# Causal attention heads: maxima rows by three two-partition DMAs, their split on GpSimd, expert weights fetched later, and another fixed order of TensorE

### Which function is being tuned?

```python
att = softmax(where(causal, q @ k.T / sqrt(8), -inf))   # q, k: (2, 16, 1024, 8)
y = (att @ v).transpose(0, 2, 1, 3).reshape(2, 1024, 128)
x = x + y @ Wc
```

### What does the change do?

Per group, the six DMAs of one partition each become three of two partitions (the same part for both halves), and each is issued as soon as its part is ready rather than after the whole split. VectorE keeps only the negation that takes the maxima out of PSUM; the four operations of the split run on GpSimd, in the plan's order with the copies of the values. The expert weights are asked for at the first E of group 7 rather than of group 2. `A_ORDER` is another string with the same number of units of each kind. In it the first E of groups 0 to 7 stands 5, 20, 22, 22, 22, 22, 22 and 14 places behind the group's T; before, it stood 5, 18, 11, 11, 13, 11, 13 and 8 places behind.

```diff
-A_ORDER = ("SSSSSSSSSSSSSSSSSSSSTSSSSEESESWESESWESESWESESWESESWESEEWSEEWTESEWSESBEEWSEEWSEEWWSESBEEWSESWESESEWSE"
-           "SWESESEEWSEEWSEEWWSEEBTEESWESEEWSESWESWESBESEWSESWESWESESWESESWESEEWSEEWESEWSESTEEWESEBESSEWEWSESWES"
-           "BESEWESEWSESWESWESEWESEWESEEWWSESBESEWTEESWEEWSSWSBEESESWESESEWSESWESESWESESWESEEWSEEWESEWSESTEEWESE"
-           "BESSEWEWSESWESBESEWESEWSESWESWESEWESEWESEEWWSESBESEWTEESWEEWSSWSBEESESWESESEWSESWESESWESESWESEEWSEEW"
-           "ESEWSEETEEBEEWWEEEWWEEEBWEEWEWEEWEEWEEWEEEWEWEEEBEWEWWWB")
+A_ORDER = ("SSSSSSSSSSSSSSSSSSSSTSSSSEESESWESESWESESWESESWESESWESEEWSEEWTESEWSESWESEBESEWEWSESWESBESWESESEWSESWE"
+           "SESWESESEEWSEEWTESESWWESBESEWESEWEWSEEWSESBESWESESWESESEWSESWESESEEWSEEWTESESWWESBESEWESEWEWSEEWSESB"
+           "ESWESESWESESEWSESWESESEEWSEEWTESESWWESBESEWESEWEWSEEWSESBESWESESWESESEWSESWESESEEWSEEWTESESWWESBESEW"
+           "ESEWEWSEEWSESBESWESESWESESEWSESWESESEEWSEEWTESESWWESBESEWESEWEWSEEWSESBESWESESWESESEWSESWESESEEWSEEW"
+           "TEEEWEWEEEWEWEEWEWBEEEWBEWEEWEEWEEWEEEWEEWEWEEEWEBEEWWWB")
...
-        MAX_IN = 16 * 2 * A_MAXROWS
+        MAX_IN = 16 * A_MAXROWS
...
-                    sp.wait_ge(max_split, 4 * (grp + 1))
                     slot = (grp // A_PER_SEQ) * (A_HEADS // 2) + 2 * (grp % A_PER_SEQ)
-                    for half in range(2):
-                        for part in range(A_MAXROWS):
-                            at = half * A_SIDE + A_ROWS + part
-                            sp.dma_start(qa[at:at + 1, slot:slot + 2, :].rearrange("p s t -> p (s t)"),
-                                         max_parts[16 * half:16 * half + 16, grp % 2, part, :]).then_inc(max_rows[grp % 2], 16)
+                    for part in range(A_MAXROWS):
+                        sp.wait_ge(max_split, 4 * grp + (1, 3, 4)[part])
+                        sp.dma_start(qa[A_ROWS + part::A_SIDE, slot:slot + 2, :].rearrange("p s t -> p (s t)"),
+                                     max_parts[:, grp % 2, part, :]).then_inc(max_rows[grp % 2], 16)
...
-                for grp in range(A_GROUPS):
+                def values(grp):
                     if grp >= 2:
                         pool.wait_ge(pv_done, STEPS * (grp - 1))
                     tile, head = SEQ_TILES * (grp // A_PER_SEQ), A_GROUP * (grp % A_PER_SEQ)
                     pool.tensor_copy(v_pad[:, grp % 2, :, :, 0:A_HEAD],
                                      v[:, tile:tile + SEQ_TILES, head:head + A_GROUP, :]).then_inc(v_ready, 1)
+
+                def split(grp, use):
+                    if grp >= 2:
+                        pool.wait_ge(max_rows[grp % 2], MAX_IN * (grp // 2))
+                    pool.wait_ge(side_free, use + 1)
+                    pool.tensor_copy(max_parts[:, grp % 2, 0, :], neg_max[:]).then_inc(max_split, 1)
...
+                values(0)
+                values(1)
+                for item in A_PLAN:
+                    kind, grp, n = item
+                    if kind == "T":
+                        split(grp, A_SIDE_USE[item])
+                    elif kind == "B" and n == 1 and grp + 2 < A_GROUPS:
+                        values(grp + 2)
...
-                        if n == 0 and grp == 2:
+                        if n == 0 and grp == A_GROUPS - 1:
                             act.dma_start(g.moe_w1[:], d["L0_ffn_W1"].rearrange("e c f -> c e f")).then_inc(g.moe_in, 16)
                             act.dma_start(g.moe_w2[:], d["L0_ffn_W2"].rearrange("e (k p) c -> p e k c", p=P)).then_inc(g.moe_in, 16)
...
                 def split(grp, use):
                     dve.wait_ge(side_ready, use + 1)
-                    if grp >= 2:
-                        dve.wait_ge(max_rows[grp % 2], MAX_IN * (grp // 2))
+                    if grp:
+                        dve.wait_ge(max_split, 4 * grp)
                     dve.tensor_scalar(neg_max[:], side[0:MROWS, 0:P], -1.0, None, ALU.mult).then_inc(side_free, 1)
-                    dve.wait_ge(side_free, use + 1)
-                    dve.tensor_copy(max_parts[:, grp % 2, 0, :], neg_max[:]).then_inc(max_split, 1)
...
```

More of the change, by code:

```diff
@@ L499, in _ @@
                                      v[:, tile:tile + SEQ_TILES, head:head + A_GROUP, :]).then_inc(v_ready, 1)
+                def split(grp, use):
[3 more added lines that the diff above has]
+                    pool.tensor_copy(max_parts[:, grp % 2, 0, :], neg_max[:]).then_inc(max_split, 1)
+                    pool.wait_ge(max_split, 4 * grp + 1)
+                    pool.tensor_tensor(max_rest[:], neg_max[:], max_parts[:, grp % 2, 0, :], ALU.subtract).then_inc(max_split, 1)
+                    pool.wait_ge(max_split, 4 * grp + 2)
+                    pool.tensor_copy(max_parts[:, grp % 2, 1, :], max_rest[:]).then_inc(max_split, 1)
+                    pool.wait_ge(max_split, 4 * grp + 3)
+                    pool.tensor_tensor(max_parts[:, grp % 2, 2, :], max_rest[:], max_parts[:, grp % 2, 1, :],
+                                       ALU.subtract).then_inc(max_split, 1)
+                values(0)
[6 more added lines that the diff above has]
+                        values(grp + 2)
             @block.tensor
```

### What does the profiler show before the change?

The page is one execution under the profiler, slowest core; times in us unless marked ns, Lnnn a source line. Parts: engine busy times, 40 slices in busy tenths (PEclk is TensorE's granted clock), DMA queues, the critical chain, the costliest instruction groups (busy, mean ns, idle before and its releaser), DMA issues. The chain is left out here.

```text
span 1280.9 us, 22666 instructions
## 1 busy us (share of the span) xinstructions
PE 1011.3 (79%) x8430; PEld 657.5 (51%) x8430; DVE 741.9 (58%) x1158; ACT 610.3 (48%) x871; POOL 248.5 (19%) x279
## 2 busy tenths in 40 slices
PE   6457788788879999997838755748886986688878
PEld 4222333332457777776527753337774542477635
DVE  3687677776141111113566846768865757778665
ACT  2305666565634434443667533625553445355533
POOL 0000000000000000000006921166641012666320
PEclk8758989898869999999768978969998998699989
DMA  4421150000000000000000002012220021122201
GB/s 132 136 62 35 55 121 27 2 3 2 2 2 1 0 0 0 1 0 13 5 0 0 0 5 79 19 38 80 69 82 1 1 70 39 31 83 67 67 1 34
DMA packets 34339, 43.62 MB, mean 34 GB/s; under 512 B 11102, under 2 KB 20190, under 8 KB 34014
## 3 DMA queue, kind: packets, MB, share of 16 engines
q1 hardware_dynamic: 32196, 38.57, 10.5%
q10 hardware_dynamic: 2080, 4.19, 1.3%
HBM read 21.31 MB, written 4.19 MB: 20 GB/s over the span
## 5 line engine op out<-in xcount | busy, mean ns | idle before, releaser
L612 ACT ACTIVATE hd_probs<-hd_ring 128x1024 f32<-128x1024 f32 (+1 forms) x192 | 147.4, 811 | 117.1 <-PE hd_ring L537 77.8
L819 PEld LDWEIGHTS moe_ps<-early_moe_w,moe_hidden 128*128 128x128 f32 x1024 | 133.2, 192 | 57.6 <-issue 57.1
L863 ACT ACTIVATE moe_hidden<-moe_ps,moe_b 128x512 f32<-128x512 f32 x128 | 87.9, 687 | 129.7 <-PE moe_ps L808 129.7
L907 DVE SCALAR_TENSOR_TENSOR all_x<-moe_ps,moe_weight,all_x 128x128 f32 x128 | 36.0, 344 | 186.5 <-PE moe_ps L819 186.5
L630 DVE TENSOR_REDUCE hd_block_max<-hd_ring 128x2 f32<-128x1024 f32 x96 | 115.5, 1220 | 33.0 <-PE hd_ring L515 23.3
L819 PE MATMUL moe_ps<-early_moe_w,moe_hidden 128*128 128x128 f32 x1024 | 133.7, 275 | 0.0
L808 PE MATMUL moe_ps<-moe_xT,early_moe_w 128*128 x256 | 132.0, 603 | 0.0
L515 PE MATMUL hd_ring<-att_ka,att_qa 48*128 48x512 bf16 (+3 forms) x384 | 69.8, 378 | 36.1 <-PEq L57 17.7
L537 PE MATMUL hd_ring<-att_qa,att_ka 51*128 51x512 bf16 (+3 forms) x384 | 66.0, 360 | 28.4 <-DMA att_qa<-hd_max_parts 21.3
L1660 PE MATMUL lq_ps<-lq_wqkv,lq_hs 128*128 128x512 f32 x192 | 84.8, 603 | 3.6 <-POOL lq_hs L1638 3.6
L562 PE MATMUL hd_ot<-hd_probs,hd_v_pad 128*32 128x512 f32 (+3 forms) x768 | 87.2, 537 | 0.0
(11 more groups left out here) (320 smaller groups left out, 2144.1 us busy)
## 6 DMA issues: line engine op xcount, KB each, us to landing
lw_v_before<-la_v SPq DMA_DIRECT2D x64, 130.0 KB, 2.3
lw_v_now<-la_v SPq DMA_DIRECT2D x32, 260.0 KB, 2.4
att_parts<-prj_parts SPq DMA_DIRECT2D x24, 128.0 KB, 2.4
att_qa<-att_parts SPq DMA_DIRECT2D x96, 32.0 KB
early_moe_w<-L_ffn_W ACTq DMA_DIRECT2D x1, 2048.0 KB
la_turn<-c_local_turn SPq DMA_DIRECT2D x2, 1024.0 KB, 6.2
att_ka<-att_parts SPq DMA_DIRECT2D x16, 96.0 KB
lq_wqkv<-L_ffn_wqkv SPq DMA_DIRECT2D x6, 256.0 KB
```

What stands on the lines that cost most here:

```text
L612: act.activation(probs[:, n // 2 % A_PROBS, :, p, 0:w], ring[:, buf, :, 0:w], ACT.Exp).then_inc(free[buf], 1)
L819: mm = pe.matmul(ps[:, EO + e % 2, tl * P:(tl + 1) * P], hidden[:, k % 4, tl * P:(tl + 1) * P], g.moe_w2[:, e, c, :], start=(c == 0 and tl ...
L863: act.activation(hidden[:, k % 4, :], ps[:, k % 4, :], ACT.Gelu_apprx_tanh, bias=b1[:, e, c:c + 1]).then_inc(gelu_done[k % 4], 1)
```

### What were the times without the change?

| what | value |
|---|---|
| median of 3 runs | 1280.48 us (1279.72 to 1282.49) |
| the profiled execution | 1282.66 us, span 1280.9 us, granted clock 0.891 |
| PE, DVE, ACT, POOL busy | 1011.3, 741.9, 610.3, 248.5 us |
| exponent matmuls (L537), first and last start | 98.0 and 342.6 us |
| turns of the maxima (L578), first and last start | 89.5 and 316.3 us |
| expert weights (L605, L606), issued | 154.7 and 155.4 us |
| first expert matmul (L808), start | 372.0 us |

### What did the forecast say?

TensorE was taken to set the pace in the causal heads, its remaining time going into waits. The terms -19 - 2 - 1.5 + 4.5 + 1.5 summed to about -16.5 us, giving 1264 us, range 1254 to 1276.

### Faster or slower?

Run time went down by 2.6%.

The changed kernel takes 1248.37 us (median; 1244.22 to 1250.86) against 1281.49 us. The ratio is 0.9737, with a 95% interval of 0.9701 to 0.9773, so it is faster by some 33 us. The forecast was 1264 us, with a range of 1254 to 1276. The way was right and the size half of what was measured.

What follows compares the result with a forecast made beforehand.

Steps and rivals of the forecast that it cites:

- The waits would lose 19 us of 21.3: Causal heads: 19 of TensorE's 21.3 us of waits for the maxima's rows would go; group 0 keeps about 1 us.
- The clock would give 1 to 2 us: TensorE's clock, 0.83 and 0.85 in head stretches with these waits, may give back 1 or 2 us.
- 4 to 5 us would come back as waits for the ring of three PSUM buffers: Heads: work competing for three ring buffers brings back 3 to 6 us of waits for VectorE and ScalarE, summed as +4.5.
- 1 to 2 us would come back in the last group: Last group of the heads: more exponents left without scores beside them, costing 1 to 2 us, summed as +1.5.
- VectorE's four operations, 8 us in all, would free the ring by about 2 us: Heads, 8 groups: VectorE loses four operations of 0.2 to 0.3 us each, 8 us in all, freeing perhaps 2 us.
- The late weights would free the rows of group 2: The 6.7 us row landing falls where expert weights move; moved to the last group, they start after the rows landed.
- The strongest way to a slower kernel: Weights hold up the last group's rows or first expert matmul, and the order meets the ring badly: 1286 us; slower 0.07.

### Why the prediction had the way right and the size wrong

The main cause of the gain is that the waits of TensorE for the maxima's rows are gone, 21.3 us before and 1.4 us after, and that a wait of that kind costs more than its length. With seven idle waits of 3.1 us (21.4 us in all) put into the changed kernel, it took 1281.27 us, against 1248.37 us without them and 1281.49 us before the change. With spare matmuls run inside the same waits it took 1265.71 us. Some 15 us thus belong to the clock behind the waits, and the rest to the waits themselves: some 17 us by the medians, 20 us by the ratios to the old kernel, which was timed anew beside each series of runs.

The same test on the old kernel did not show the price in its time. With spare matmuls put into its waits for the rows it took 1277.72 us, a ratio of 0.9991 (0.9958 to 1.0024). In its trace the heads were 7.2 us shorter at a clock of 0.96, and the filling had outlasted some waits. So the 15 us are shown for waits of known length put into the changed kernel; for the old kernel's own waits they are read from its trace.

- **The waits would lose 19 us of 21.3.** Right: they lost 19.9 us. The one wait that stays is that of group 0, whose place in the order is unchanged (1.4 us; 1 us was expected). The distance of the first exponent in groups 2 to 6 had been put at 11 to 18 places before the change; it was 11 to 13, and 18 is that of group 1. Nothing hangs on it.
- **The clock would give 1 to 2 us.** This is the step that failed: the term was mis-sized. The 2512 matmuls of the heads took 207.59 us before and 192.76 us after, 14.8 us less. The rows for it had been read: granted clocks of 0.83 and 0.85 in two stretches of 40 us. They were taken as a small correction. (That the clock is 1.00 where TensorE never waits is true of the trace from 380 us on, but stands in neither of the two rows named for it.) By rows, the heads before had a mean clock of 0.89 over 256.8 us; at the lower of the two levels, 1.2 of 2.4 GHz, that makes 56 us (0.11 x 256.8 / 0.5). After, it is 0.97 over 221.4 us, 13 us. In rows of 0.2 us TensorE was busy for 45 us at the lower level before and 8 us after. Those 37 us of work at half speed would be worth some 18 us, an estimate that takes every matmul to need half the time at full clock; 14.8 us were measured, and what makes the difference stays open. The Trainium skill, "TensorE: Matmul & The Clock Gate", section "HAM oscillation — how this bites in real kernels", counts such time as throttled time x (1 - 1.2/2.4). By that rule the 43 us between 56 and 13 come to an estimate of 21 us; the trace has 14.8 us, and TensorE was not busy in all of the 43 us.
- **4 to 5 us would come back as waits for the ring of three PSUM buffers.** They did not. The waits for a ring buffer were 18.2 us in the heads before and 17.2 us after, with 2.1 us new where the matmuls of the values wait for ScalarE. The term was put in with no row behind it.
- **1 to 2 us would come back in the last group.** About right: from the last turn of the maxima to the last output, TensorE's idle time other than the wait for the rows was 2.0 us before (30.0 us less 24.83 busy and 3.2 waiting) and 4.0 us after (29.8 less 25.80).
- **VectorE's four operations, 8 us in all, would free the ring by about 2 us.** They left VectorE (169.69 us busy in the heads before, 161.12 us after), but what that alone is worth was not run by itself. Of the 8.2 us of waits for VectorE's maxima that this term leaned on, only 3.7 us lay in the heads; the rest came earlier.
- **The late weights would free the rows of group 2.** The wait of 5.9 us did lie where the weights moved (its last row transfer was issued at 154.9 us, the weights at 154.7 us), but no run moved the weights alone in the old order. In the new order it is no term of its own: the changed kernel with the weights asked for at group 2 again took 1246.06 us, no measurable difference to late weights.
- **The strongest way to a slower kernel, weights that hold up the end, 1286 us.** It did not come about: they were asked for at 287.8 us, and the first expert matmul started at 338.9 us without waiting for them.

The sum by the traces: waits for the rows -19.9 us (forecast -19), the same work faster -14.8 us (forecast -1.5), other idle time -0.7 us (27.9 us before, 27.2 us after; forecast -2, +4.5 and +1.5, or +4). That is 35.4 us less in the heads; 2.1 us come back behind them and they start 0.2 us later, which gives the 33.1 us by which the first expert matmul is earlier. Of the 16.6 us of the miss (16.5 forecast, 33.1 measured) the clock is 13.3, the other idle time 4.7 and the waits 0.9 us, less the 2.3 us behind and at the start of the heads.

The two halves of the change overlap. With the new order alone the kernel took 1255.64 us, with the DMAs, the split and the late weights alone 1257.2 us; the waits left were 3.0 and 1.9 us. Each still ran its heads at a mean clock of 0.95, against 0.97 with both, in part because the clock rose later at the start of the heads in these two traces. How much of the last 7 to 9 us that both together bring is owed to the change itself was not separated, and neither were the three DMAs from the split on GpSimd.

### What carries over to other kernels?

Where TensorE sets the pace, price a wait of it twice: its own length, and the work behind it that runs at the lower clock. The granted clock averaged over a stage, against the stage's length, gives an upper estimate of the second price before anything is built (21 us here, 14.8 us measured). Here the two prices were of like size, 17 to 20 us and some 15 us. And look for two changes that remove the same wait: either alone gave 21 to 25 of the 33 us that both gave.

### What did the runs show of the hardware?

- Seven idle waits of 3.1 us were each followed by TensorE at half its clock, for 3 to 7 us (0.61 and 0.71 in the two windows of 5 us behind one), and the same waits filled with matmuls whose results were thrown away by none (1.00). Useless work on an otherwise waiting TensorE made the kernel 15 us faster.
- The row of 5 us that holds such a wait can still show 1.00, and the fall stands in the rows behind it. Who looks only at the waiting window misses it. In the wait of 5.9 us the fall came within the wait (0.50 from 158 to 161 us, TensorE idle).
- A long wait is not needed. In the old kernel the clock fell behind a wait of 1.6 us (0.68 from 150 to 153 us, after 1.53 us of work in the 3 us before). With the new order alone the clock went to 0.50 for 4 us and more after a stretch in which the longest wait was 1.0 us, but TensorE was busy only 1.46 and 1.01 us of two windows of 2 us.
- The heads start at the lower clock in every trace, and how long that lasts differs for the same matmuls: 11.2 us in the changed kernel and 14.9 us with the weights asked for earlier.
- GpSimd took 0.285 and 0.417 us for the split's operations of 32x128, where VectorE had taken 0.214 and 0.280 us. A DMA issue of two rows cost SyncE 0.496 us, one of one row 0.589 us, so the issues of a group add up to 1.5 us instead of 3.5 us.
